# GNN layer and top-2 experts on one core: who takes the first normalisation

**Profiler page.** How to read it: one execution, slowest core, us unless ns; L and a number is a source line. 1 busy time by engine, 2 the same in 40 slices (tenths; PEclk the granted TensorE clock), 3 DMA queues, 4 the chain that set the end, 5 groups by cost and what they waited for, 6 DMA issues and landing times.

```text
span 2849.2 us, 44067 instructions
## 1 busy us (share of the span) xinstructions
PE 2119.9 (74%) x6238; PEld 1039.1 (36%) x6239; DVE 2125.3 (75%) x5760; ACT 746.6 (26%) x2117; POOL 1845.5 (65%) x1908
## 2 busy tenths in 40 slices
PE   0767777677777777739999999999999955577870
PEld 0533433333444444312222222222222224266660
DVE  7678877776777777688888888888888877754446
ACT  9811111000000000023333333333333356133330
POOL 0167777777777777767777777777777720067770
PEclk9977667877988899869999999999999975589995
DMA  3133333353333333343333333333333362023338
GB/s 112 65 105 102 102 101 104 103 165 104 105 105 104 104 105 104 104 144 105 104 104 105 105 104 104 105 105 104 104 105 104 104 195 91 28 83 99 100 99 286
DMA packets 159746, 312.12 MB, mean 110 GB/s; under 512 B 36870, under 2 KB 99273, under 8 KB 159689
## 3 DMA queue, kind: packets, MB, share of 16 engines
q0 software_dynamic: 90240, 246.54, 29.5%
q1 hardware_dynamic: 69449, 65.01, 7.0%
HBM read 271.58 MB, written 39.84 MB: 109 GB/s over the span
## 4 chain that ended last, share of the span: by engine, by line
POOL 33%; DMA 23%; issue 18%; PE 8%; DVE 5%; ACT 4%; ACTq 3%; POOLq 1%; DVEq 1%; SPq 0%
POOL ring L464 32%; DMA ring<-h_rows,stage 10%; DMA ring<-xw_rows,stage 8%; PE ps L1391 4%; DMA ring<-x_rows,stage 4%; PE ps L1508 2%; ACTq L613 2%; ACT stage L607 1%; ACT rows L695 1%; DMA ring<-pick_rows 1%; PE ps L1497 1%; DVE rows L1305 1%; ACT ring L626 1%; PE ps L1517 1%; DVE big L1103 1%
## 5 line engine op out<-in xcount | busy, mean ns | idle before, releaser
L1391 PE MATMUL ps<-ring,onehot 128*128 x3712 | 1676.0, 565 | 420.9 <-ACTq L628 233.8
L949 DVE TENSOR_TENSOR rows<-rows,ps 128x257 f32 (+1 forms) x1856 | 1029.6, 555 | 464.6 <-PE ps L1391 442.1
L1391 PEld LDWEIGHTS ps<-ring,onehot 128*128 128x128 f32 x3712 | 670.0, 211 | 1414.9 <-issue 1385.0
L464 POOL DMA_INDIRECT ring<-xw_rows,stage x832 | 802.8, 965 | 264.0 <-issue 226.4
L464 POOL DMA_INDIRECT ring<-h_rows,stage x832 | 802.5, 965 | 258.5 <-issue 227.7
L936 DVE TENSOR_SCALAR onehot<-iota_row,erow,nblk 128x128 f32<-128x128 f32 x1888 | 692.7, 369 | 2.4 <-issue 2.0
L626 ACT ACTIVATE ring<-ring 128x256 f32<-128x256 f32 x832 | 346.4, 416 | 674.2 <-DMA ring<-h_rows,stage 674.2
L607 ACT COPY stage<-idx_i 128x8 int32 (+1 forms) x208 | 40.8, 197 | 925.8 <-DMA ring<-xw_rows,stage 629.8
L488 POOL DMA_INDIRECT ring<-x_rows,stage x108 | 108.9, 1009 | 232.0 <-ACT stage L726 206.4
L817 DVE TENSOR_TENSOR big<-big 128x256 f32<-128x256 f32 x448 | 170.1, 421 | 3.8
L506 POOL DMA_INDIRECT pick_rows<-ring,stage x108 | 107.7, 997 | 35.4 <-issue 27.1
(11 more groups left out here) (189 smaller groups left out, 1240.9 us busy)
## 6 DMA issues: line engine op xcount, KB each, us to landing
ring<-xw_rows,stage POOLq DMA_INDIRECT x832, 2.8
ring<-h_rows,stage POOLq DMA_INDIRECT x832, 2.7
ring<-pick_rows SPq DMA_DIRECT2D x14, 896.0 KB, 8.6
xw_rows<-rows SPq DMA_DIRECT2D x7, 896.0 KB, 4.1
h_rows<-rows SPq DMA_DIRECT2D x7, 896.0 KB, 4.2
x_rows<-rows SPq DMA_DIRECT2D x7, 896.0 KB, 4.0
rows<-in_x SPq DMA_DIRECT2D x6, 896.0 KB, 10.5
ring<-in_x SPq DMA_DIRECT2D x7, 768.0 KB, 6.8
```

The lines of the kernel that those rows point to most:

```text
L464: pool.indirect_dma_start(ring[:, (slot + 1) % TURN, 0:D], None, table, bass.IndirectOffsetOnAxis(ap=stage[:, h, c:c + 1], axis=0))\
L949: v.tensor_tensor(row, row, bank[(GROUP * h + c) % ACC_BUFS][:, 0:width], ALU.add).then_inc(added, 1)
L1391: mm(bank[s % ACC_BUFS][:, 0:width], onehot[:, h, c, :], ring[:, ds(chunks[c] % TURN, 1), 0:width].rearrange("p a d -> p (a d)"), start=Tr ...
```

**Old kernel.**

| | us |
|---|---|
| median of 3 runs (2841.16 to 2846.10) | 2843.45 |
| the profiled execution | 2851.16 |
| its span, first to last instruction | 2849.2 |
| busy: TensorE, VectorE, GpSimd, ScalarE | 2119.9, 2125.3, 1845.5, 746.6 |

**Task.**

```python
edge_index = jnp.stack([src, dst])              # 106250 edges, 6250 nodes, D = 256
x = x + gnn(layernorm(x), edge_index, W_root, W_neigh, b)
x = x + moe(layernorm(x), router_w, w1, b1, w2, b2)

def gnn(X, edge_index, W_root, W_neigh, b):
    row, col = edge_index
    neigh_mean = segment_sum(X[col], row) / denom
    H = relu(X @ W_root + neigh_mean @ W_neigh + b)
    diffs = abs(H[row] - H[col]) ** 2
    return tanh(segment_sum(diffs, row) / denom)
```

**Patch.** Three edits. GpSimd takes over the normalising instruction of each block from ScalarE, as a `tensor_scalar` with `rstd` and `nmr`, in a queue written out for 49 blocks; the clearing of groups 0 to 4 now stands between blocks 20 and 48 of it. For groups 0 and 1 (14 blocks) VectorE takes mean and variance with `bn_stats` and `bn_aggr`, ahead of the sort's steps 12 and 16, and scales them to what ScalarE would have left in `nmean` and `ssq`; ScalarE sums and squares the other 35 blocks. `NORM_STEP` goes from 62 to 48, and the three key turns from blocks 38, 42 and 46 to block 40, block 46 and behind the last block.

```diff
 NODE_BITS = 13
 TURN_FROM = (1, 1, 0)
 TURN_BANK = (4, 5, 4)
-TURN_AT_BLOCK = (38, 42, 46)
+TURN_AT_BLOCK = (40, 46)
 TURN_AT_ENTRIES = (18, 20, 22)
 SORT_PACE = 0.44
-NORM_STEP = 62
+NORM_STEP = 48
+STAT_GROUPS = 2
+STAT_STEPS = (12, 16)
 COUNTS_AT_BLOCK = 26
 COUNT_TURNS = 17
 TABLE_TURN = 21
...
             return flat.rearrange("p (a b) -> p a b", a=shape[0]) if len(shape) == 2 else flat
 
         bn6 = small(TBLK, 6)
+        stat = STAT_GROUPS * TBLK
+        first_bn = oh_flat[:, 0:6 * stat].rearrange("p (j c) -> p j c", j=stat)
+        first_mv = oh_flat[:, 6 * stat:8 * stat].rearrange("p (j c) -> p j c", j=stat)
         mv = sb("mv", [P, TBLK, 2], f32)
         t7 = sb("t7", [P, 6, TBLK], f32)
         lg = small(2, TBLK, N_EXP)
...
         pool_step, consts = sem("pool_step"), sem("consts")
         dve_step = sem("dve_step")
         sums_done, ssq_done, std_done = sem("sums_done"), sem("ssq_done"), sem("std_done")
+        stat_step, stats_ready = sem("stat_step"), sem("stats_ready")
         rstd_ready, xn_done = sem("rstd_ready"), sem("xn_done")
         xw_stored = [sem(f"xw_stored{g}") for g in range(TGRP)]
         act_step = sem("act_step")
...
                     gather_turn(table, base, i)
 
 
-            for g in range(TGRP):
+            def normed(t):
+                if t >= 2:
+                    pool.wait_ge(tr_done, t - 1)
+                pool.sem_inc(pool_turn, 1)
+                pool.tensor_scalar(xn[:, t % 2, :], rows[:, t, 0:D], rstd[:, t:t + 1], nmr[:, t:t + 1],
+                                   ALU.mult, ALU.add).then_inc(xn_done, 1)
+
+            def zero_group(g):
                 pool.wait_ge(xw_stored[g], 16)
                 if g < TGRP - 1:
                     pool.memset(rows[:, g * TBLK:(g + 1) * TBLK, D:2 * D + 1], 0.0).then_inc(rows_zero, 1)
+
+            pool.wait_ge(rstd_ready, 1)
+            for t in range(BLOCKS):
+                normed(t)
+                g, past = divmod(t - 2 * TBLK, TBLK)
+                if g >= 0 and past == TBLK - 1:
+                    zero_group(g)
+            for g in range(TGRP - 2, TGRP):
+                zero_group(g)
             gather_pass(xw_dram, 0)
 
             for g in range(TGRP):
...
             for b in range(early_counts):
                 count(0, b, b, first=b < 2)
 
-            act.wait_ge(s_x[0], 16)
-            total(0)
-            for g in range(TGRP):
+            for g in range(STAT_GROUPS, TGRP):
                 act.wait_ge(s_x[g], 32 if g == TGRP - 1 else 16)
-                for t in range(max(g * TBLK, 1), (g + 1) * TBLK):
+                for t in range(g * TBLK, (g + 1) * TBLK):
                     total(t)
-            act.wait_ge(sums_done, BLOCKS)
-            act.mul(nmean[:, :], sums[:, :], -1.0 / D).then_inc(act_step, 1)
+            act.wait_ge(sums_done, BLOCKS - stat)
+            act.mul(nmean[:, stat:BLOCKS], sums[:, stat:BLOCKS], -1.0 / D).then_inc(act_step, 1)
             act.wait_ge(act_step, 1)
-            with act.Fori(0, TGRP) as g:
+            with act.Fori(STAT_GROUPS, TGRP) as g:
                 for j in range(TBLK):
                     t = g * TBLK + j
                     act.activation(rows[:, ds(t, 1), D:2 * D].rearrange("p a d -> p (a d)"),
                                    rows[:, ds(t, 1), 0:D].rearrange("p a d -> p (a d)"), ACT.Square,
                                    bias=nmean[:, ds(t, 1)], accum_out=ssq[:, ds(t, 1)]).then_inc(ssq_done, 1)
-            act.wait_ge(ssq_done, BLOCKS)
+            act.wait_ge(ssq_done, BLOCKS - stat)
+            act.wait_ge(stats_ready, STAT_GROUPS)
             act.wait_ge(consts, 1)
             act.activation(std[:, :], ssq[:, :], ACT.Sqrt, bias=eps_t[:, :], scale=1.0 / D).then_inc(std_done, 1)
-            act.wait_ge(rstd_ready, 1)
-
-
-            def normed(t, par, early=False):
-                if not early:
-                    act.wait_ge(tr_done, t - 1)
-                act.activation(xn[:, par, :], rows[:, ds(t, 1), 0:D].rearrange("p a d -> p (a d)"), ACT.Identity,
-                               bias=nmr[:, ds(t, 1)], scale=rstd[:, ds(t, 1)]).then_inc(xn_done, 1)
 
             def copy_tr(t, par, early=False):
                 act.wait_ge(tr_done, t + 1)
...
                 act.wait_ge(xw_done, t + 1)
                 act.copy(rows[:, ds(t, 1), D:2 * D].rearrange("p a d -> p (a d)"), bank[par][:, 0:D]).then_inc(xw_made, 1)
 
-            normed(0, 0, True)
-            normed(1, 1, True)
             copy_tr(0, 0, True)
-            normed(2, 0)
             copy_tr(1, 1, True)
             products(0, 0)
             def two_blocks(i):
-                normed(2 * i + 1, 1)
                 copy_tr(2 * i, 0)
                 products(2 * i - 1, 1)
-                normed(2 * i + 2, 0)
                 copy_tr(2 * i + 1, 1)
                 products(2 * i, 0)
 
...
                     root_half(2 * (i - ENTRY_TURNS) + h, h)
                     add_half(i, h, 0, D, D + 1, False)
 
+            def block_stats(g):
+                own = slice(g * TBLK, (g + 1) * TBLK)
+                dve.wait_ge(s_x[g], 16)
+                for t in range(g * TBLK, (g + 1) * TBLK):
+                    last = v.bn_stats(first_bn[:, t, :], rows[:, t, 0:D])
+                last.then_inc(stat_step, 1)
+                dve.wait_ge(stat_step, 2 * g + 1)
+                for t in range(g * TBLK, (g + 1) * TBLK):
+                    last = v.bn_aggr(first_mv[:, t, :], first_bn[:, t, :])
+                last.then_inc(stat_step, 1)
+                dve.wait_ge(stat_step, 2 * g + 2)
+                v.tensor_scalar(ssq[:, own], first_mv[:, own, 1], float(D), None, ALU.mult)
+                v.tensor_scalar(nmean[:, own], first_mv[:, own, 0], -1.0, None, ALU.mult).then_inc(stats_ready, 1)
+
             sort = sorted_list(0)
             for n_step, asked in enumerate(sort):
+                if n_step in STAT_STEPS:
+                    block_stats(STAT_STEPS.index(n_step))
                 if n_step == NORM_STEP:
                     dve.wait_ge(std_done, 1)
                     step(v.reciprocal(rstd[:, :], std[:, :]))
...
             with pe.Fori(TURN_AT_BLOCK[0] // 2, TURN_AT_BLOCK[1] // 2) as i:
                 two_blocks(i)
             turn_key(1, 2)
-            with pe.Fori(TURN_AT_BLOCK[1] // 2, TURN_AT_BLOCK[2] // 2) as i:
-                two_blocks(i)
-            turn_key(2, 3)
-            with pe.Fori(TURN_AT_BLOCK[2] // 2, BLOCKS // 2) as i:
+            with pe.Fori(TURN_AT_BLOCK[1] // 2, BLOCKS // 2) as i:
                 two_blocks(i)
             multiply_xn(BLOCKS - 1, 0)
+            turn_key(2, 3)
             pe.wait_ge(xw_made, BLOCKS)
 
             def multiply_half(i, h, base, width, ready, first=False, root=None):
```

**Effect.** The kernel now needs 0.67% less time.

The changed kernel takes 2826.06 us (median of 6 runs, 2822.49 to 2828.74) where the kernel before takes 2845.33 us: a ratio of 0.9933, 95% interval 0.9921 to 0.9946, 15 to 22 us less. The forecast was 11.5 us less. The profiled executions have spans of 2849.2 and 2824.3 us.

What follows compares the result with a forecast made beforehand. The prologue, ended by VectorE's sort, was taken to bound the first gather, with the product's chain close. Waits removed less statistics gave 23.3 us, less 11.8 for collisions: 11.5 us off 2843.45, so 2832 us; range 2819 to 2848.

Steps and rivals of the forecast that it cites:

- What bounds: Prologue: VectorE's sort sets the first gather's start, gathers follow back to back; the product's chain ends close to it.
- Rival D: First gather: the start moves but the end does not, as stores, tables or gathers bind; 2843 us, 5%.
- Statistics, norm step: Prologue: VectorE's statistics cost 2 x 3.3 us, deviations ready at 55.4 us, step 48 at 55.8; the 7.73 us wait goes.
- 12 such pairs end by about 92 us: Product while ScalarE counts: 2.8 us a pair without its normalising, so neither totals (8.42 us) nor first turn (13.74) is awaited.
- The collision: Sort: GpSimd's normalising reads delay VectorE's exchanges, 42 meetings of 0.28 us, 11.8 us lost.
- 134.4 forecast without collision: Sort's last step, line 921: from 157.74 us, 23.3 us less through the waits removed minus the statistics.
- rival A: Sort: no collision, GpSimd's reads fit between exchanges as the gathers' did; gain 23.3 us, 2820 us, 20%.
- B: Sort: collisions of 0.4 to 0.69 us per meeting, 17 to 29 us, give nearly all back; 2843 us, 17%.
- C: Sort: GpSimd's instruction as long as a gather, 0.95 us, costs 35 us; 12 us slower, 2855 us, 13%.

Runs made afterwards that it cites:

- the memset and early turns: Changed kernel with GpSimd's normalisation replaced by a memset of the same tile and the first two key turns ahead of blocks 34 and 42; ratio 0.9916.
- the run with the memset: Changed kernel with GpSimd's normalising instruction replaced by a memset of the same 128x256 tile, product from a constant; first gather at 143.1 us.

**Why the prediction was right, and where it was not.**

**What bounds, right.** The first gather followed the sort's end by 1.7 us in every run whose sort ended last, and the chain from there was gathers. Rival D (start moves, end does not) did not happen.

**Statistics, norm step, right.** 3.05 us a group against 3.3; deviations at 55.6 against 55.4 us; a leftover wait of 0.37 us, and up to 1.39 us in another profile.

**"12 such pairs end by about 92 us", wrong.** Two terms of it missed. Taking ScalarE's instructions off a pair of 3.76 us gave 2.76; it took 3.28, as of the 1.0 us taken off 0.5 came back as waiting behind the counts. The twelve pairs took 102.74 - 63.13 = 39.6 us instead of 34. And for the first two blocks I had 2 us from 56.6 us on; with two matmuls in 1.06 us they lasted until 63.13 us, 4.5 us longer. The totals came at 102 us. From there the pairs went faster than the 2.54 us I gave them (119.25 - 102.74 = 16.5 us for seven, 2.36 each). TensorE reached block 40 at 119.25 instead of 110 us, and the first turn cost 1.62 us where I had none.

**The collision: the mechanism right, the size too large.** I had 42 meetings at 0.28 us, 11.8 us. The sort lost 6.8 us: 134.4 forecast without collision + 6.8 + 1.6 = 142.8, measured 142.91. That is 0.16 us for each of 42, at the lower edge of the 0.15 to 0.4 us that I gave the forecast. With the 0.11 us of free interface it would be a hold of 0.27 us, an estimate, near the 0.28 to 0.30 us for which an exchange itself held it, and not the 0.39 that I scaled from a select; the fixed 0.1 us in that scaling stands in no row. What I held against rival A was also misread: a gather takes one index a partition from `stage` and not eight. The exchanges are delayed by a GpSimd that reads and not by one that writes; how long the interface is held is inferred. The first sweep alone, by the grouped view from 56.2 to 64.3 us, in the changed kernel and with the memset and early turns:

```profile
L825 DVE TENSOR_TENSOR big<-big 128x256 f32<-128x256 f32 x18 | 7.7, 469 | 0.3
L483 POOL TENSOR_SCALAR hi_room<-rows,rstd,nmr 128x256 f32<-128x256 f32 x6 | 5.3, 881 | 55.4 <-DVE nmr L1021 52.7 <-PE ps L1349 2.7
```

```profile
L824 DVE TENSOR_TENSOR big<-big 128x256 f32<-128x256 f32 x18 | 6.8, 421 | 0.3
```

18 x 0.048 = 0.86 us for six meetings, 0.14 each. Here the Trainium skill, SBUF — State Buffer, section "Who interferes with whom", is borne out on which pairs contend (an instruction that reads, against two SBUF inputs; one that only writes, not). Its "whole instruction" (section "SBUF: two separate sides") is not, in these traces: a hold of GpSimd's 0.55 us would have cost (0.55 - 0.11) x 42 = 18 us.

**The two errors together: luck.** At the sort's end they came to 3.3 us: 146.2 forecast (134.4 + 11.8), 142.91 measured. But my account of what keeps the end from 134.4 us was only in part right. I put all of it down to collisions. With no collision at all the sort ended at 141.38 us (the run with the memset), because TensorE came to block 40 some 9 us later than I had it; the collisions fell into that delay and added 1.5 us. So one term was 5 us too large, another that I put at nothing would alone have cost 7 us, and they overlap; that the total came out near is luck.

**Rivals.** A's zero collision is excluded by the run with the memset, though its price was missed by little, and the gain of 23.3 us did not come even without collisions; B and C needed 0.4 us and more per meeting.

**The size.** 11.5 us forecast, 19.3 measured: 3.3 us from the sort, and the rest, some 4 us, behind the first gather, with no cause shown; it is no larger than what separates executions of one kernel.

**What to carry to other kernels.**

When work is taken off an engine that serves another in turn, do not subtract it from the period: write the period out as a chain, as what is queued behind the longest remaining block sets it. Two chains that end together hide each other's costs: an experiment on one (here the memset) shows its price only when the other has been moved away (here the turns). A GpSimd instruction that reads SBUF beside a VectorE that works on two SBUF operands costs both; here each cost VectorE 0.14 to 0.16 us, and not its own 0.55. And an engine's first work is not at its later pace: TensorE's first two blocks took 5.6 us where I had 2.

**What the runs showed of the hardware.**

A GpSimd `tensor_scalar` that reads 128x256 f32 delayed a VectorE busy with exchanges of two SBUF operands by 0.14 to 0.16 us, while GpSimd's own instruction went from 0.55 us at the least to 0.79 us at the median. 49 memsets of the same tile (0.31 us) delayed these exchanges by nothing; two VectorE instructions with one operand, beside a clearing memset of 1.6 us, took 1.16 and 0.94 us instead of 0.19 and 0.17. TensorE's first matmuls of 128x256 after 57 us of idleness took 1.06 us for two, the later ones 0.59, with the granted clock at 1.00 in both stretches. GpSimd's gathers came in two lengths, 946 and 949 ns at the median, by execution, and the span of the same kernel went with them, by 0.2% (2844.2 and 2849.2 us) and 0.3% (2824.3 and 2832.9 us).
